# Dense attention with the keys on partitions, and graph convolutions on two float32r parts

**Trace summary.** The page is one execution under the profiler, slowest core; times in us unless marked ns, Lnnn a source line. Parts: engine busy times, 40 slices in busy tenths (PEclk is TensorE's granted clock), DMA queues, the critical chain, the costliest instruction groups (busy, mean ns, idle before and its releaser), DMA issues.

```text
span 990.2 us, 14281 instructions
## 1 busy us (share of the span) xinstructions
PE 964.4 (97%) x5462; PEld 642.4 (65%) x5462; DVE 527.0 (53%) x841; ACT 487.5 (49%) x388; POOL 80.3 (8%) x125
## 2 busy tenths in 40 slices
PE   8999999999999999998999999999999999999996
PEld 5899999999955333235355556767676767674553
DVE  3888877656696866688522253323534326252224
ACT  5799999999957899953600010212121212110000
POOL 1111221111000400001100000000000000000000
PEclk9999999999999999999999999999999999999998
DMA  4577773343404787720000000000000000000001
GB/s 191 205 295 289 272 276 149 127 169 127 178 35 182 262 308 272 250 86 1 0 1 0 0 1 1 1 1 0 0 0 0 0 0 0 0 1 1 21 21 42
DMA packets 17789, 93.22 MB, mean 94 GB/s; under 512 B 1888, under 2 KB 7008, under 8 KB 7136
## 3 DMA queue, kind: packets, MB, share of 16 engines
q1 hardware_dynamic: 16784, 90.58, 24.4%
q10 hardware_dynamic: 976, 2.24, 0.7%
HBM read 57.16 MB, written 35.65 MB: 94 GB/s over the span
## 4 chain that ended last, share of the span: by engine, by line
PE 67%; issue 16%; ACT 10%; DVE 5%; DMA 1%; POOL 0%; SPq 0%; DVEq 0%; POOLq 0%
PE ps L1007 23%; PE ps L1208 10%; PE ps L1238 8%; PE ps L1118 8%; PE ps L1041 3%; PE ps L1176 3%; ACT big L403 2%; ACT x_now L409 2%; PE ps L1230 2%; ACT x_now L403 2%; ACT big L409 2%; PE ps L1135 1%; PE ps L1188 1%; PE ps L960 1%; PE ps L1211 1%
## 5 line engine op out<-in xcount | busy, mean ns | idle before, releaser
L1007 PEld LDWEIGHTS ps<-mov_s,big 128*128 128x128 f32 x2048 | 231.0, 192 | 5.6 <-DVE big L575 3.1
L1007 PE MATMUL ps<-mov_s,big 128*128 128x96 f32 x2048 | 234.0, 276 | 0.2 <-DVE big L575 0.2
L575 DVE TENSOR_TENSOR big<-big,adj_t 128x1024 f32<-128x1024 f32 x128 | 149.5, 1227 | 58.8 <-ACT big L382 58.1
L1118 PE MATMUL ps<-adj_t,big 128*128 (+1 forms) x640 | 142.5, 382 | 4.9 <-ACT big L495 4.3
L377 ACT ACTIVATE big<-f_all,f_half 128x2048 f32<-128x2048 f32 x64 | 124.7, 1991 | 7.2 <-PE ps L1007 6.6
L1208 PE MATMUL ps<-node_b,q_blk 128*128 128x512 f32 x256 | 123.0, 603 | 0.0
L382 ACT ACTIVATE big<-big 128x2048 f32<-128x2048 f32 x64 | 118.3, 1896 | 0.0
L1118 PEld LDWEIGHTS ps<-adj_t,big 128*128 128x128 bf16 x640 | 62.7, 98 | 81.9 <-issue 5.5
L1238 PE MATMUL ps<-node_a,f_all 128*128 128x256 f32 x512 | 113.8, 380 | 0.0
L1238 PEld LDWEIGHTS ps<-node_a,f_all 128*128 128x128 f32 x512 | 95.8, 190 | 13.2 <-DVE f_all L847 1.0
L518 ACT ACTIVATE f_all<-ps 128x512 f32<-128x512 f32 x32 | 19.1, 598 | 156.8 <-PE ps L1230 156.8
(11 more groups left out here) (139 smaller groups left out, 1021.8 us busy)
## 6 DMA issues: line engine op xcount, KB each, us to landing
odd_heads<-big SPq DMA_DIRECT2D x32, 1024.0 KB, 3.9
node_a<-in_adjT SPq DMA_DIRECT2D x16, 1024.0 KB, 5.9
f_all<-odd_heads SPq DMA_DIRECT2D x16, 1024.0 KB, 4.8
big<-odd_heads SPq DMA_DIRECT2D x16, 1024.0 KB, 4.8
x_now<-in_xT SPq DMA_DIRECT2D x2, 1024.0 KB, 6.4
x_now<-in_x SPq DMA_DIRECT2D x1, 2048.0 KB, 8.7
out<-x_now SPq DMA_DIRECT2D x4, 512.0 KB, 2.9
w_all<-in_weights ACTq DMA_DIRECT2D x1, 1792.0 KB, 8.0
```

Of the source, the lines that this page charges most:

```text
L575: v.tensor_tensor(tile[:, :, o:o + N // 2], tile[:, :, o:o + N // 2], row[:, :, o:o + N // 2], ALU.mult).then_inc(mask_done, 1)
L1007: mm = pe.matmul(ps[:, HEAD_BANKS * (k % 2) + b // PER_BANK, o:o + MOVING], att_tile(k)[:, :, b * P:(b + 1) * P], mov_s[:, k, :], start=Fa ...
L1118: return pe.matmul(ps[:, c, :], parts[layer][s][:, j, c * P:(c + 1) * P], adj_t[:, j, bass.ds(m * CH, CH)], start=s == 0 and j == 0, stop= ...
```

**Timings so far.**

- time, median of 3 runs (lowest to highest): 993.46 us (992.55 to 994.05)
- the profiled execution's own time: 992.04 us
- its span in the trace: 990.2 us
- PE busy: 964.4 us, 97% of the span
- PE's weight loads busy: 642.4 us, 65%
- DVE busy: 527.0 us, 53%
- ACT busy: 487.5 us, 49%
- POOL busy: 80.3 us, 8%
- granted TensorE clock, mean share of full speed: 0.995
- first graph convolution, its first to its last matmul: about 469 to 570 us
- dense attention's scores, values and transposes: about 609 to 883 us
- second graph convolution: about 884 to 981 us

**Computes.**

```python
x = _layernorm(x + _L0_gnn_ref(x, adj, adj, ...))       # masked attention of 4 heads, and MLPs
# L1, graph convolution
A_ = adj + eye; d = rsqrt(A_.sum(axis=1))
x = _layernorm(x + relu(((A_ * d[:, None] * d[None, :]) @ x) @ W1))
# L2, dense attention
q, k, v = x @ Wq + bq, x @ Wk + bk, x @ Wv + bv
x = _layernorm(x + softmax(q @ k.T / 16 + adj + adj, axis=-1) @ v)
# L3, graph convolution
dis = (adj.sum(axis=1) + 1e-8) ** -0.5
x = _layernorm(x + ((dis[:, None] * adj * dis[None, :]) @ x) @ W3.T + b3)
```

**Modification.** The convolutions cut the scaled x into two parts of type float32r (`split`, on DVE: a high part, and the rest) in place of three of bf16. The moving operand has to have the same type, so ACT copies the adjacency from bf16 to a float32r buffer `wide` of 16 x 512 columns for each chunk of 512 nodes (`widen`), pair of blocks by pair as PE lets go of them; two pairs of banks take the products in turn. The attention now goes by eight blocks of 256 queries, with the keys on partitions. The scores come out transposed, as 16 blocks of 128 keys x 256 queries; DVE adds twice the adjacency as it moves them from PSUM to SBUF (`keep_scores`) and takes the maximum over the key blocks, PE turns this and spreads the maximum of each query over all partitions (`turn_max`, `spread_max`), DVE subtracts it (`shift`), and ACT takes the exponential in place. No transposes of probabilities are left, and the sum of a query's probabilities is column 257 of the values' product. The loops of these stages are unrolled. The functions that fall away stand above.

```diff
+big_r = [nc.alloc_sbuf_tensor_at(f"big_r{k}", [P, NB, F], F32R, offset=base["big"] + 4 * k * NB * F) for k in range(2)]
+high = [big_r[1][:, :, :], big_r[0][:, :, :]]
+low_0 = big_r[0][:, :, :]
+low_1 = nc.alloc_sbuf_tensor_at("w_r", [P, (NG - 1) * GB, F], F32R, offset=base["w_all"])[:, :, :]
+low_2 = [nc.alloc_sbuf_tensor_at(n + "_r", [P, 2, F], F32R, offset=base[n])[:, :, :] for n in ("v0_s", "wv0_s")]
+def low(layer, b):
+    if layer == 0:
+        return low_0[:, b, :]
+    if isinstance(b, int) and b >= (NG - 1) * GB:
+        b -= (NG - 1) * GB
+        return low_2[b // 2][:, b % 2, :]
+    return low_1[:, b, :]
+wide = nc.alloc_sbuf_tensor_at("wide", [P, NB, CH], F32R, offset=base["f1_all"])
...
+    def widen(layer, p):
+        m, k = divmod(p, WIDE)
+        if m and k < WIDE - 1:
+            act.wait_ge(wide_used, (WIDE - 1) * (NC * layer + m - 1) + k + 1)
+        elif m:
+            act.wait_ge(full["ax"], FB * (NC * layer + m))
+        act.activation(wide[:, 2 * k:2 * k + 2, :], adj_t[:, 2 * k:2 * k + 2, m * CH:(m + 1) * CH],
+                       ACT.Copy).then_inc(wide_ready, 1)
+    act.wait_ge(loops_set, 2)
+    for t in range(NG):
+        act.wait_ge(ln_shift_ready, t + 1)
+        for b in range(GB):
+            o = (b % 2) * F
+            ins = act.activation(x_now[:, GB * t + b, :], ps[:, 2 * t + b // 2, o:o + F], ACT.Identity,
+                                 scale=ln_rs[:, t % 2, b:b + 1], bias=ln_shift[:, t % 2, b:b + 1])
+        ins.then_inc(ln_done, 1)
+        for p in range(2 * t, 2 * t + 2):
+            widen(0, p)
     def drain_ax(layer):
-        with act.Fori(0, NC) as m:
+        for m in range(NC):
+            if m + 1 < NC:
+                for k in range(WIDE - 1):
+                    widen(layer, WIDE * (m + 1) + k)
             for c in range(FB):
...
+                act.wait_ge(full["ax"], FB * (NC * layer + m) + c + 1)
+                if c == 0 and m:
+                    act.wait_ge(full["z"], 2 * (NC * layer + m))
+                act.activation(ax_chunk[:, c, :], ps[:, ax_bank(m) + c, :], ACT.Copy).then_inc(kept["ax"], 1)
+            if m + 1 < NC:
+                widen(layer, WIDE * (m + 2) - 1)
     drain_ax(0)
...
+    for n in range(NI):
+        for q in range(QUARTERS):
+            tile = prob_t[:, n % 2, q * BPC:(q + 1) * BPC, :]
+            act.wait_ge(shifted, QUARTERS * n + q + 1)
+            act.activation(tile, tile, ACT.Exp).then_inc(p_ready, 1)
+    for p in range(WIDE):
+        if p == 0:
+            act.wait_ge(o_full, NB - 2)
+        elif p == WIDE // 2:
+            act.wait_ge(o_full, NB)
+        widen(1, p)
     drain_ax(1)
...
-    def cut_scale(cut, ln, g, rem):
+    def split(layer, ln, g):
         v.wait_ge(ln_done, g + (NG * ln + 1))
...
+        hi = high[layer][:, bass.ds(GB * g, GB), :]
+        v.tensor_tensor(hi, x_now[:, bass.ds(GB * g, GB), :],
+                        dinv[:, layer, bass.ds(g, 1), :].rearrange("p a b -> p (a b)").unsqueeze(2).broadcast_to([P, GB, F]),
+                        ALU.mult).then_inc(high_ready, 1)
+        if layer == 0:
+            v.wait_ge(full["l0"], 8 if g % 2 else 4)
+        v.wait_ge(high_ready, g + (NG * layer + 1))
+        for t in range(GB):
+            b = GB * g + t
+            row = (lambda a: a[:, b, :]) if isinstance(b, int) else (lambda a: a[:, bass.ds(b, 1), :])
+            lo = low(layer, b) if isinstance(b, int) else low_1[:, bass.ds(b, 1), :]
+            ins = v.scalar_tensor_tensor(lo, row(x_now), dinv[:, layer, bass.ds(g, 1), t],
+                                         row(high[layer]).bitcast(F32), ALU.mult, ALU.subtract)
+        ins.then_inc(low_ready, 1)
...
+    def keep_scores(n):
+        tile = prob_t[:, n % 2]
+        for k in range(NB // 2):
+            v.wait_ge(s_full, (NB // 2) * n + k + 1)
+            v.scalar_tensor_tensor(tile[:, 2 * k:2 * k + 2, :], adj_t[:, 2 * k:2 * k + 2, n * ICH:(n + 1) * ICH], 2.0,
+                                   ps[:, k % 4, :].rearrange("p (b i) -> p b i", b=2), ALU.mult, ALU.add)\
+                .then_inc(s_kept, 1)
+            if k % 4 == 3:
+                half_k = k // 4
+                v.wait_ge(s_kept, (NB // 2) * n + k + 1)
+                v.tensor_reduce(col_max[:, half_k, :],
+                                tile[:, 8 * half_k:8 * half_k + 8, :].rearrange("p b i -> p i b"), AX.X, ALU.max)\
+                    .then_inc(part_max, 1)
+        v.wait_ge(part_max, 2 * n + 2)
+        v.tensor_tensor(col_max[:, 0, :], col_max[:, 0, :], col_max[:, 1, :], ALU.max).then_inc(col_max_ready, 1)
+    def keep_row_max(n):
+        v.wait_ge(t_full, n + 1)
+        v.tensor_reduce(row_max[:], ps[:, 6, 0:ICH].rearrange("p (b j) -> p b j", b=2), AX.X, ALU.max)\
+            .then_inc(row_max_ready, 1)
+    def shift(n):
+        v.wait_ge(m_full, n + 1)
+        for q in range(QUARTERS):
+            tile = prob_t[:, n % 2, q * BPC:(q + 1) * BPC, :]
+            v.tensor_tensor(tile, tile, ps[:, 7:8, 0:ICH].broadcast_to([P, BPC, ICH]), ALU.subtract)\
+                .then_inc(shifted, 1)
+    def finish(ib):
+        t = ib % GB
         v.wait_ge(o_full, ib + 1)
+        v.reciprocal(row_inv[:, ib:ib + 1], ps[:, 4 + ib % 2, F:F + 1]).then_inc(inv_ready, 1)
         v.wait_ge(inv_ready, ib + 1)
...
+        v.scalar_tensor_tensor(x_now[:, ib, :], ps[:, 4 + ib % 2, 0:F], row_inv[:, ib:ib + 1],
+                               x_now[:, ib, :], ALU.mult, ALU.add).then_inc(o_kept, 1)
+        v.wait_ge(o_kept, ib + 1)
+        ins = v.bn_stats(ln_st[:, 0, t, :], x_now[:, ib, :])
         if t == GB - 1:
             ins.then_inc(ln_stats, 1)
...
+    def normalise_group(g):
         ln_measure(2, g, 0)
         ln_apply(2, g, 0)
...
+        split(1, 2, g)
     for k in range(4):
         keep_values(k)
-    row_max(0, 0)
+    v.memset(vals[:, :, F:F + 1], 1.0).then_inc(kept["v"], 1)
+    v.wait_ge(loops_set, 4)
+    keep_scores(0)
     for k in range(4, 8):
         keep_values(k)
-    with v.Fori(0, NG - 1) as g:
-        attend_group(g)
-    attend_group(NG - 1)
+    keep_row_max(0)
+    shift(0)
+    for n in range(1, NI):
+        keep_scores(n)
+        if n % 2 and n > 1:
+            normalise_group((n - 3) // 2)
+        finish(2 * n - 2)
+        keep_row_max(n)
+        shift(n)
+        finish(2 * n - 1)
+    finish(NB - 2)
+    finish(NB - 1)
+    normalise_group(NG - 1)
...
+        def ax(m, js):
+            for j in js:
+                if j % 2 == 0:
+                    pe.wait_ge(wide_ready, WIDE * (NC * layer + m) + j // 2 + 1)
+                for s, ready in enumerate((high_ready, low_ready)):
+                    if m == 0 and j % GB == 0:
+                        pe.wait_ge(ready, NG * layer + j // GB + 1)
+                    for c in range(FB):
+                        part = (low(layer, j) if s else high[layer][:, j, :])[:, c * P:(c + 1) * P]
+                        mm = pe.matmul(ps[:, ax_bank(m) + c, :], part, wide[:, j, :],
+                                       start=j == 0 and s == 0, stop=j == NB - 1 and s == 1)
+                        if j == NB - 1 and s == 1:
+                            mm.then_inc(full["ax"], 1)
+                if j % 2 and j < NB - 1:
+                    mm.then_inc(wide_used, 1)
         def z(m):
...
+        for m in range(NC):
+            ax(m, range(GB))
+            if m:
+                z(m - 1)
+            ax(m, range(GB, NB))
         z(NC - 1)
...
+    def scores(n):
+        for k in range(NB // 2):
+            fill = (NB // 2) * n + k
+            if fill >= 4:
+                pe.wait_ge(s_kept, fill - 3)
+            for b in range(2):
+                for f in range(FB):
+                    mm = pe.matmul(ps[:, k % 4, b * ICH:(b + 1) * ICH],
+                                   feat_3[:, f, (2 * k + b) * P:(2 * k + b + 1) * P],
+                                   feat_2[:, f, n * ICH:(n + 1) * ICH], start=f == 0, stop=f == FB - 1)
+            mm.then_inc(s_full, 1)
+    def turn_max(n):
+        pe.wait_ge(col_max_ready, n + 1)
+        for b in range(2):
+            mm = pe.transpose(ps[:, 6, b * P:(b + 1) * P], col_max[:, 0, b * P:(b + 1) * P], ident[:])
+        mm.then_inc(t_full, 1)
+    def spread_max(n):
+        pe.wait_ge(row_max_ready, n + 1)
+        for b in range(2):
+            mm = pe.matmul(ps[:, 7, b * P:(b + 1) * P], row_max[:, b:b + 1].broadcast_to([P, P]), ident[:],
+                           start=True, stop=True)
+        mm.then_inc(m_full, 1)
+    def values(n, b):
+        if n:
+            pe.wait_ge(o_kept, 2 * n + b - 1)
+        for j in range(NB):
+            if b == 0 and j % BPC == 0:
+                pe.wait_ge(p_ready, QUARTERS * n + j // BPC + 1)
+            mm = pe.matmul(ps[:, 4 + b, 0:F + 1], prob_t[:, n % 2, j, b * P:(b + 1) * P], vals[:, j, :],
+                           start=j == 0, stop=j == NB - 1)
         mm.then_inc(o_full, 1)
     value_blocks(range(4))
     pe.wait_ge(kept["qk"], 16)
```

(155 more changed lines are left out.)

69 lines of the change are left out of this document (16 added, 53 removed).

**Estimate beforehand.** PE was taken to bound all three stages, the other engines having slack. From 993.5 us, 36 for the attention and 53 for the convolutions came off, giving 904; 2 for small waits made 906 us, range 895 to 926.

**Effect.** The edit saved 8.4% of the run time.

The changed kernel takes 910.57 us (median of 4 runs, 910.17 to 911.12) against 993.75 us (median of 4 runs, 992.55 to 994.81) before: 83.2 us less, a ratio of 0.9164 with a 95% interval of 0.9153 to 0.9175. The forecast was 906 us, range 895 to 926.

What follows compares the result with a forecast made beforehand.

Steps and rivals of the forecast that it cites:

- Attention: Attention stage: a block of 256 queries takes 28.3 us against 33.2 for two of 128; eight blocks save 39 us.
- the ends: Either end of the attention, where PE waits for maximum, shift and exponential: some 3 us lost, leaving 36 us gained.
- DVE fits under PE: Attention blocks: DVE's work is about 18 us, 21 with its share of the normalisation, and fits under 28.
- PE's lead of four banks: Attention: PE's lead of 6.9 us just covers the shift and the finish that precede the next drain.
- Float32r goes in one pass: Convolutions: float32r streams at the bf16 rate, so 64 matmuls take 13.8 us, 6.9 less per chunk.
- the half rate: Convolutions, rival: float32r at half the bf16 rate, 27.6 us for 64 matmuls, 1,012 us in all; slower was given 0.06.
- forecast to gain 53 us: Both convolution layers: 27.6 us less per layer from float32r, less the second drains, stated as 53 us saved.
- a second drain at each end: Convolutions: a second drain at each end gives back 0.6 us of the gain.
- Widening stays under PE: Convolutions: ACT's eight widenings, each under 1.2 us, stay under PE's time.
- Small waits: Whole kernel: 2 us added to the sum of 904 for small waits.

**Why the prediction was right, and which term was mis-sized.**

The main cause: PE has less to do in stages in which its instructions stand end to end. The kernel takes 83.2 us less (993.75 to 910.57). In the two profiled executions the span fell by 81.1 us (990.2 to 909.1) and PE's busy time by 83.1 (964.4 to 881.3). Of the 82.5 us that the traces show in the changed stages, the two convolutions give 48.2 and the attention 34.3.

**Attention: right.** The forecast priced 256 queries at 28.3 us where two blocks of 128 took 33.2, by dropping the transposes and the matmuls that add the adjacency. It measured 28.39. It set 3 us aside for the ends and 36 for the gain; the stage gained 34.3 of the 39.2 that eight blocks were to save, so the ends took 4.9. PE's waits there are 0.8, 0.5 and 2.5 us, and the clock fell after the last. With 32 unused transposes put back into each block the kernel took 941.6 us in one run, 31.0 more, against 28.7 priced: PE's time there is not hidden behind DVE.

**DVE fits under PE: right, but by less than stated, and by a price taken from another kind of reduction.** The forecast took 2,048 elements of reduction at 2.28 us, the old kernel's duration for elements that stand in order. The new one walks over key blocks, 256 elements apart, and took 3.69. DVE was busy 47.1 of each 60 us, 22.3 a block, where 21 was forecast: two reductions cost 2.8 us more a block, and the other operations about 1.5 less than priced. That PE's lead of four banks, 6.9 us, covers the shift of the scores and the finish of a result was right: DVE began to drain the next scores 5.8 us after PE had begun them (694.11 and 699.90). What is left is small in the blocks with a group to normalise: DVE had finished the last reduction of the maximum at 692.0 us and PE wanted it at 693.7. With the new attention but the old three-part cuts on DVE, which take 3.0 us more, PE waited 1.2 us in three blocks and the kernel took 965.2 us, 6 more than the two gains add up to; with half of each reduction left out as well, the waits went and it took 961.0. The Trainium skill's page "SBUF — State Buffer", in its section on the DMA port swizzle, says that SBUF has 16-byte cachelines and that each access that crosses to a new line pays a penalty. The reduction's 3.69 against 2.28 us agrees with that in kind. The two also differ in that the old one read PSUM and the new one SBUF; but where 512 elements in order were reduced to 4 in the same program, it took 0.686 us from SBUF and 0.692 from PSUM, so the place by itself is not the reason. They differ as well in the number of results, 256 of 8 elements against one of 2,048, and no run here separates that from the step.

**Float32r goes in one pass: right, but mis-sized.** No row of the kernel before had that type. The forecast took it at the rate of bf16, 0.216 us for 512 columns, and named the half rate (1,012 us) as the way to a slower kernel. It ran in one pass at 0.230 in the first convolution and 0.235 in the second, so a chunk of 64 takes 14.7 and 15.0 us and not 13.8: 8.4 us over eight chunks. This is the term that missed. In the same order with bf16 parts the matmul took 0.216 and the kernel 902.1 us, 8.5 less. Between the two traces, 9.1 us apart, the convolutions account for 8.1; 1.5 more is a clock that did not fall at the attention's end in that execution, and 0.5 is lost by a later entry. So the type and not the bank order or ACT's widening is what costs. The other way round, with float32 in its place and only one part, a 512-column product took two records of 0.429 us and the kernel 1,009 us in one run, slower than the 993.75 of before. The Trainium skill's page "TensorE: Matmul & The Clock Gate", in "Wait — 56ns, not 53.3ns?", gives 215.7 ns from start to start for 512 columns at full clock; the bf16 matmuls here agree at 0.216, and the float32r ones, at 0.230 and 0.235, do not.

The convolutions were forecast to gain 53 us and gained 48.2. The forecast's own terms, 27.6 us for each of two layers less 0.6 for a second drain at each end, add up to 54, not 53. About 3 us of the 8.4 came back in terms that it had not priced or had priced too high: six of the eight weight groups took 3.27 us and not 3.45, PE waited less for the cuts at the start of each convolution (2.0 and 0.7 us in the first against 2.6 and 1.7, none in the second against 0.6), and the second drain cost 0.26 us at each end and not 0.6.

**Widening stays under PE: right.** ACT takes 1.07 us for two blocks of 128 x 512, and the 16 blocks 8.6 us, in a chunk for which PE takes 14.7 us.

**Small waits: 2 us were set aside.** All of PE's waits in these stages came to 7.3 us before and to 9.4 after, 2.1 more, and this contains the waits at the ends of the attention, for which 3 us had been set aside apart. The rest of what was lost there is clock. After PE had stood still for 2.0 us at the first convolution it was granted 0.52 and 0.63 of its clock for 8 us, and after 2.5 us at the end of the attention 0.57 for 4 us, stretches that run partly at the 1.2 GHz level instead of 2.4. With PE kept busy by matmuls of zeros through both waits the clock stayed full and the kernel took 908.7 us, 1.9 less; the traces show 1.2 us less at the first convolution and 1.7 less at the attention's end. The fall does not come in every execution: with bf16 parts the clock stayed full after the same wait of 2.5 us.

**What to carry to other kernels.**

Where one engine's instructions stand end to end, price a rewrite by that engine's new instructions and check the others' sum against the new, shorter period; a change that moves work to DVE and shortens PE's period closes the gap from both sides. Take a reduction's price from one that reads in the same pattern and writes as many results. When a new operand type decides the sign of the result, name its rates as the rivals, and look for what is wanted of it: here two float32r parts beat three bf16 ones, and two bf16 parts, where their precision is enough, would be cheaper still.

**What the runs showed of the hardware that was not expected.**

- A 512-column float32r matmul takes one record and 0.230 us from start to start in the first convolution (0.235 in the second), beside 0.216 for bf16 in the same order and 2 x 0.429 for float32. Its weight load is as long as that of f32, 0.19 us, against 0.10 for bf16. Whether this is why it is slower was not tried.
- A maximum over eight blocks with a step of 256 f32 elements took 3.69 us for 2,048 elements, and one over four blocks 1.93 for 1,024, against 2.28 for 2,048 read in order from PSUM. Reading from SBUF is not the reason: in the changed kernel, reductions of 512 elements in order take the same time from either (line, form, count | busy, mean ns | idle before).

```profile
L699 DVE TENSOR_REDUCE deg<-ps 128x4 f32<-128x512 f32 x1 | 0.7, 692 | 0.0
L699 DVE TENSOR_REDUCE deg<-v_s 128x4 f32<-128x512 f32 x1 | 0.7, 686 | 0.0
```

- After the same wait of 2.49 us on the same instruction, the granted clock was 0.57 in the following 4 us of the changed kernel and 1.00 in those of the kernel with bf16 parts.
